# Fewer bias pieces, full-tile transposes, another gate order and one power in a fused attention block

## The diff under test

The orders of the steps stay as they are. The bias of the bank with three regions is written by one product with 512 columns, from a second pair of rows. The transposes of experts 2 and 3 take all 128 rows and become ordinary products with the identity. The context half of the gate sums goes ahead of the half that waits for the transposed x. Both reciprocal roots of a row come from one power over 8 columns, and the second normalized tile is only filled in the 128 columns that are read.

```diff
-        ones_r = sb("ones_r", [P, P], F32R)
+        ones_r = [sb(f"ones_r{k}", [P, P], F32R) for k in range(2)]
...
             def rs(p):
                 pool.wait_ge(x1_ready, 2 * p + 2)
                 wait(pool, x12_ready, 2 * p)
-                own.link(rsqrt(r1[:], mv1[:, :, 1], EPS_X, G))
-                own.link(pool.tensor_tensor(rtmp[:], r1[:], r1[:], ALU.mult))
-                own.link(pool.tensor_tensor(rtmp[:], rtmp[:], mv1[:, :, 1], ALU.mult))
-                own.link(rsqrt(r2[:], rtmp[:], EPS_FFN, G))
-                pool.tensor_scalar(rp1[:], r1[:], 1.0, 1.0, ALU.mult, ALU.add)
-                pool.tensor_tensor(r2[:], r2[:], r1[:], ALU.mult)
-                own.link(pool.tensor_scalar(rtmp[:], mv1[:, :, 0], -1.0, 0.0, ALU.mult, ALU.add))
-                pool.tensor_tensor(off1[:], rtmp[:], r1[:], ALU.mult)
-                pool.tensor_tensor(off2[:], rtmp[:], r2[:], ALU.mult).then_inc(rs_ready, 1)
+                own.mark(pool.tensor_scalar(r12[:, 0], mv1[:, :, 1], 1.0, EPS_X, ALU.mult, ALU.add))
+                own.link(pool.tensor_scalar(r12[:, 1], mv1[:, :, 1], 1.0 + EPS_FFN, EPS_X * EPS_FFN, ALU.mult, ALU.add))
+                r = r12[:].rearrange("p k g -> p (k g)")
+                own.link(pool.tensor_tensor(r, r, minus_half[:, 0:2 * G], ALU.pow))
+                own.mark(pool.tensor_scalar(rp1[:], r12[:, 0], 1.0, 1.0, ALU.mult, ALU.add))
+                own.link(pool.tensor_scalar(neg_mean[:], mv1[:, :, 0], -1.0, 0.0, ALU.mult, ALU.add))
+                own.mark(pool.tensor_tensor(off12[:, 1], neg_mean[:], r12[:, 1], ALU.mult))
+                pool.tensor_tensor(off12[:, 0], neg_mean[:], r12[:, 0], ALU.mult).then_inc(rs_ready, 1)
...
             def xn_step(p, b):
...
-                for g in range(b * T, (b + 1) * T):
-                    ins = pool.tensor_scalar(xn[:, g], xr[p % 2][:, g], r2[:, g:g + 1], off2[:, g:g + 1], ALU.mult, ALU.add)
-                ins.then_inc(xn_ready, 1)
+                for g, n in ((b * T, D), (b * T + 1, P)):
+                    ins = pool.tensor_scalar(xn[:, g, 0:n], xr[p % 2][:, g, 0:n], r12[:, 1, g:g + 1], off12[:, 1, g:g + 1], ALU.mult, ALU.add)
+                ins.then_inc(xn_ready, 1)
...
             def x12(p, b):
+                pool.wait_ge(xn_ready, 2 * p + b + 1)
                 for g in range(b * T, (b + 1) * T):
-                    ins = pool.tensor_scalar(xr[p % 2][:, g], xr[p % 2][:, g], rp1[:, g:g + 1], off1[:, g:g + 1], ALU.mult, ALU.add)
+                    ins = pool.tensor_scalar(xr[p % 2][:, g], xr[p % 2][:, g], rp1[:, g:g + 1], off12[:, 0, g:g + 1], ALU.mult, ALU.add)
...
             def bias(p):
...
-                dve.tensor_tensor(ob_r[F_ROW:F_ROW + 1], ob_raw, ob_r[0:1].bitcast(F32), ALU.subtract)
+                own.link(dve.tensor_tensor(ob_r[F_ROW:F_ROW + 1], ob_raw, ob_r[0:1].bitcast(F32), ALU.subtract))
+                for row in (0, F_ROW):
+                    for lo, hi in ((0, S), (S, S + P), (S + P, D)):
+                        dve.tensor_copy(ob_r[2 * F_ROW + row:2 * F_ROW + row + 1, lo:hi], ob_r[row:row + 1, 0:hi - lo])
...
             def gate(p):
                 dst = bank.free(("gate",), p)
-                pe.wait_ge(xqt_ready, 4 * p + 4)
                 pe.wait_ge(kx_loaded[p % 2], 32 * (p // 2 + 1))
                 if p == 0:
                     pe.wait_ge(gate_ready, 1)
                 for c in range(C):
-                    mm(dst[c * GT:(c + 1) * GT], gate_w[:, c], xq_t[p % 2][:, c].rearrange("p b i -> p (b i)"), True, False)
+                    mm(dst[c * GT:(c + 1) * GT].rearrange("p (b i) -> p b i", b=PB), gate_w[:, C + c], kx_t[p % 2][:, c:PB * C:C], True, False)
+                pe.wait_ge(xqt_ready, 4 * p + 4)
                 for c in range(C):
-                    ins = mm(dst[c * GT:(c + 1) * GT].rearrange("p (b i) -> p b i", b=PB), gate_w[:, C + c], kx_t[p % 2][:, c:PB * C:C], False, True)
+                    ins = mm(dst[c * GT:(c + 1) * GT], gate_w[:, c], xq_t[p % 2][:, c].rearrange("p b i -> p (b i)"), False, True)
...
             def nt(p, k):
...
-                            ins = pe.transpose(dst[:, n:n + TE], xn[0:TE, b * T, (2 + c) * P:(3 + c) * P], ident[0:TE, 0:TE])
+                            ins = mm(dst[:, n:n + TE], xn[:, b * T, (2 + c) * P:(3 + c) * P], ident[:, 0:TE], True, True)
...
             def o(p, k):
...
-                mm(dst[:, 0:n], ones_r[:], ob_r[:, 0:n], True, False)
+                mm(dst[:], ones_r[e][:], ob_r[:], True, False)
...
                 if k == 0:
                     for b in range(PB):
                         late = dst[:, S + b * P:S + (b + 1) * P]
-                        mm(late, ones_r[:], ob_r[:, 0:P], False, False)
                         ins = mm(late, a0[:, S + b * P:S + (b + 1) * P], wo[:, 0, 0:P], False, True)
```

More of the change, by code:

```diff
@@ L219, in xattn_ffn @@
         mv1 = sb("mv1", [P, G, 2])
-        r1, rp1, r2, rtmp, off1, off2 = (sb(n, [P, G]) for n in ("r1", "rp1", "r2", "rtmp", "off1", "off2"))
+        r12, off12 = (sb(n, [P, 2, G]) for n in ("r12", "off12"))
+        rp1, neg_mean = (sb(n, [P, G]) for n in ("rp1", "neg_mean"))
         xn = sb("xn", [P, G, D])
@@ L491, in _ @@
             ob_zeroed = own.mark(dve.memset(ob_r[:].bitcast(F32), 0.0))
-            ones_zeroed = own.mark(dve.memset(ones_r[:].bitcast(F32), 0.0))
+            for k in range(2):
+                ones_zeroed = own.mark(dve.memset(ones_r[k][:].bitcast(F32), 0.0))
             own.after(ones_zeroed)
-            for row in (0, F_ROW):
-                ins = dve.memset(ones_r[row:row + 1].bitcast(F32), 1.0)
+            for k in range(2):
+                for row in (2 * k * F_ROW, (2 * k + 1) * F_ROW):
+                    ins = dve.memset(ones_r[k][row:row + 1].bitcast(F32), 1.0)
             ins.then_inc(dve_zeros, 1)
```

## The computation

```python
x = x + xattn(layernorm(x), ctx, ctx)        # gated causal attention (mLSTM form), 4 heads, head norm
x = x + ffn(layernorm(x))                    # attention over 4 "experts" of 64 rows each, 8 heads

# in ffn, expert e sees and writes only the first m columns
for e in range(4):
    m = 512 // 2 ** e
    xm = layernorm(xe, norm_w, norm_b)[..., :m]
    q, k, v = (xm @ w[:, :m].T + b for w, b in ((q_w, q_b), (k_w, k_b), (v_w, v_b)))
...
    out = attn_out[:, rows_of_e, :m] @ o_w[:m, :m] + o_b[:m]     # padded with zeros to 512, plus x
```

## The kernel as it stood

| what | value |
|---|---|
| time, median of three runs | 471.02 us (471.0 to 472.44) |
| time of the profiled execution | 470.15 us |
| its span | 468.4 us |
| TensorE (PE) busy | 440.6 us, 94% of the span |
| VectorE, ScalarE, GpSimd busy | 286.6, 293.9, 253.6 us |
| TensorE busy from 130 to 360 us | 229.76 of 230 us |
| TensorE and VectorE busy from 44 to 82 us | 32.39 and 37.09 of 38 us |
| TensorE waits for GpSimd's `xn`, whole span | 0.7 us in 2 waits |
| TensorE waits for GpSimd's `x_in` after the first 24 us | 1.2 us in 2 waits |
| GpSimd `xn`, 128 x 512 | 32 of 786 ns in the mean |
| GpSimd power of 128 x 4 | 16 of 1,014 ns in the mean |

### One profiled run, no edit

One profiled execution on the slowest core, in us unless ns is written; L12 is line 12 of the kernel. 1 busy time (PEld: TensorE's weight loads), 2 busy tenths in 40 slices (PEclk: granted clock), 3 DMA queues, 4 the chain that ended last, 5 costly groups with the idle time before them and its releaser, 6 DMA issues.

```text
span 468.4 us, 9253 instructions
## 1 busy us (share of the span) xinstructions
PE 440.6 (94%) x3070; PEld 332.8 (71%) x3070; DVE 286.6 (61%) x836; ACT 293.9 (63%) x801; POOL 253.6 (54%) x434
## 2 busy tenths in 40 slices
PE   2878699999999999999999999999999999999994
PEld 2667477768777778668776777768776878577662
DVE  5468999454467789560478787933367959511222
ACT  2446363599967723797756943776868642696760
POOL 6546296959453276977038654883136147852230
PEclk9999999999999999999999999999999999999999
DMA  8778939121058149020138348200046060000033
GB/s 261 236 251 261 364 98 318 40 92 45 2 156 283 58 135 313 7 89 0 46 116 265 117 127 268 57 1 0 1 152 210 1 181 2 1 1 0 1 92 90
DMA packets 49620, 55.51 MB, mean 119 GB/s; under 512 B 2276, under 2 KB 35108, under 8 KB 49573
## 3 DMA queue, kind: packets, MB, share of 16 engines
q1 hardware_dynamic: 49572, 54.92, 37.2%
HBM read 46.46 MB, written 8.45 MB: 117 GB/s over the span
## 4 chain that ended last, share of the span: by engine, by line
PE 75%; POOL 9%; DVE 8%; issue 2%; DMA 2%; ACT 2%; DVEq 0%; ACTq 0%; POOLq 0%
PE gen L769 58%; PE attn L769 7%; PE gen L922 5%; PE gen L780 2%; DVE xr L596 2%; DVE um L583 2%; POOL x_off L422 1%; POOL u_rs L444 1%; DMA mb<-m_rows 1%; POOL xn L465 1%; DVE stat L602 1%; POOL x_in L429 1%; POOL r L417 1%; DMA x_in<-in_x 1%; POOL prob L478 1%
## 5 line engine op out<-in xcount | busy, mean ns | idle before, releaser
L478 POOL TENSOR_SCALAR prob<-prob,p_inv 128x256 f32<-128x256 f32 x128 | 63.1, 513 | 91.4 <-DVE p_inv L617 91.3
L612 DVE TENSOR_REDUCE neg_max<-attn 128x4 f32<-128x1024 f32 x32 | 39.0, 1220 | 60.6 <-PE attn L769 60.5
L737 ACT ACTIVATE prob<-attn,neg_max 128x256 f32<-128x256 f32 x128 | 59.0, 489 | 10.7 <-DVE neg_max L612 10.5
L769 PE MATMUL gen<-n,wk 128*128 128x256 f32 (+1 forms) x320 | 61.3, 339 | 0.0
L769 PE MATMUL gen<-wv,n 128*128 128x512 f32 x128 | 60.6, 596 | 0.0
L769 PE MATMUL gen<-vx,mb 128*128 128x129 f32 x384 | 52.9, 277 | 2.1 <-DVE mb L542 2.0
L769 PEld LDWEIGHTS gen<-n,wk 128*128 128x128 f32 x320 | 49.2, 191 | 7.5 <-issue 3.9
L769 PEld LDWEIGHTS gen<-vx,mb 128*128 128x128 f32 x384 | 48.0, 192 | 5.8 <-issue 3.1
L643 ACT ACTIVATE prob_t<-gen 128x512 f32<-128x512 f32 x64 | 37.9, 602 | 19.5 <-PE gen L922 19.2
L542 DVE SCALAR_TENSOR_TENSOR mb<-gen,mb 128x384 f32<-128x384 f32 x56 | 30.9, 554 | 30.5 <-PE gen L769 23.4
L643 ACT ACTIVATE um<-gen 128x258 f32<-128x258 f32 x64 | 24.7, 391 | 34.5 <-PE gen L769 34.0
(11 more groups left out here) (115 smaller groups left out, 846.4 us busy)
## 6 DMA issues: line engine op xcount, KB each, us to landing
kx_t<-in_ctx_t SPq DMA_DIRECT2D x16, 512.0 KB, 6.9
vx<-in_ctx SPq DMA_DIRECT2D x32, 256.0 KB, 6.4
mb<-m_rows SPq DMA_DIRECT2D x16, 512.0 KB, 5.7
xr<-in_x SPq DMA_DIRECT2D x8, 1024.0 KB, 6.3
x_in<-in_x SPq DMA_DIRECT2D x14, 512.0 KB, 4.2
out<-xr SPq DMA_DIRECT2D x8, 512.0 KB, 2.8
out<-xr SPq DMA_DIRECT2D x16, 256.0 KB, 3.6
xn<-in_x SPq DMA_DIRECT2D x2, 512.0 KB, 7.0
```

The lines of the kernel that those rows point to most:

```text
L478: ins = pool.tensor_scalar(prob[:, b, s, u], prob[:, b, s, u], p_inv[:, b, j, u, i:i + 1], 1.0, ALU.mult, ALU.mult)
L612: dve.tensor_reduce(neg_max[:, b, j].rearrange("p u i -> p (u i)"), attn[n % 2][:].rearrange("p u (i k) -> p u i k", i=2), AX.X, ALU.max, ...
L737: ins = act.activation(prob[:, b, 2 * j + i, u], attn[n % 2][:, u, i * S:(i + 1) * S], ACT.Exp, bias=neg_max[:, b, j, u, i:i + 1], accum_o ...
L769: return pe.matmul(dst, lhs, rhs, start=first, stop=last, skip_group_check=True)
```

## A guess before measuring

TensorE was taken as the limit from 130 to 360 us, behind a start of waits and a full VectorE from 44 to 82 us. Terms -1.2 + 0.8 - 1.1 - 1.4 + 1.6 = -1.3 us gave 469.7 us, within 467.2 to 472.2.

## On the chip

Change in run time: -0.45%.

| | before | after |
|---|---|---|
| time, median of 7 runs each | 471.02 us (469.76 to 472.44) | 468.80 us (467.93 to 469.24) |
| ratio | | 0.9955, 95% interval 0.9937 to 0.9973 |
| time of the profiled execution | 470.15 us | 468.08 us |
| its span | 468.4 us | 466.3 us |
| TensorE busy | 440.6 us | 440.4 us |

A third wait of TensorE on the tile `xn`, 0.6 us at 19.7 us before and 0.7 us now, is for the second pair's input, which lies in that tile at the start.

A forecast was written before the change was run, and what follows sets the result against it.

The forecast's parts named there:

- GpSimd's shorter work: One power and less normalizing per pair on GpSimd: -1.0 us near 65 and 69 us, -0.4 us near 380 us.
- The gate order: Context half fills the first gate's 0.79 us wait for the last transposed input: -0.8 us, and -0.3 us at the third pair.
- TensorE is full from 130 to 360 us and the start is a chain of waits: TensorE limits from 130 to 360 us, waits chain before 82 us; VectorE is full from 44 to 82 us.
- Fewer bias pieces: One 512-column bias product per bank on TensorE; only fixed parts go, about 0.15 us per pair, 1.2 us in all.
- The quarter transposes as products: Two quarter transposes on TensorE become four passes: about 0.05 us lost, 16 times, +0.8 us.
- Six copies on VectorE: Six more one-row copies, some 1.8 us inside VectorE's full stretch; about 1.6 us should come out at TensorE near 89 us.
- the strongest way to slower: Copies cost 2.5 us, faster GpSimd is absorbed behind VectorE's chain, new products take full passes: 473.0 us; slower by over 0.3%: 0.13.

## Looking back

### Why the prediction came out right, and which of its terms did not

The time fell from 471.02 to 468.80 us, 2.2 us, where 1.3 us and 469.7 us had been forecast. **The main cause is two shortened chains. The gate sums no longer wait for the last transposed input; and GpSimd's shorter work lets VectorE through about 1 us faster near 62 to 65 us and has the normalized tile ready before TensorE wants it near 380 us.** The gate order alone took the kernel from 471.14 to 469.85 us (ratio 0.9976, 0.9959 to 0.9992), GpSimd's single power and smaller tile alone to 469.69 us (0.9961, 0.9944 to 0.9979). The parts that act on TensorE's own work gave about nothing together: its busy time is 440.6 us before and 440.4 us after. The sum came out near the measured time partly by luck, since several of its terms were off and their errors partly cancelled.

- **That TensorE is full from 130 to 360 us and the start is a chain of waits** was right. In the profiled executions, which both had a granted clock of 1.00 from 13 to 466 us, TensorE was 1.35 us ahead of the kernel before at its wait near 58 us, 1.0 us ahead at 129.9 us, 1.1 us at 348 us, 1.8 us at 384 us, and 2.1 us at the end. With the gate order alone the lead near 58 us was 0.7 us. Part of the 1.35 us may be scatter of the start: the first gate sum of kernels whose code is the same up to there comes up to 1.35 us apart.
- **The gate order, forecast at 1.1 us**, was right. From the second batch's transposes to the first gate sum it took 4.55 us before and takes 3.70 us now, 0.85 us less, and the third gate's wait of 0.29 us is gone; alone the order was worth 1.1 us by its ratio (0.0024 x 471).
- **GpSimd's shorter work, forecast at 1.4 us** (1.0 near 65 and 69 us, 0.4 near 380 us), measured 1.8 us by its ratio (0.0039 x 471, interval 1.0 to 2.6), but about half of it came by another path. TensorE's waits of 0.22 us for the normalized tile and 0.76 us for `x_in` near 65 and 69 us are gone, and most of that time comes back as a longer wait for the next `x_in` near 88 us: 0.42 us before, 1.00 us with this part alone, 1.06 us in the changed kernel. What stays there is VectorE's, which the forecast left out. Its cast and subtraction of one row took 905 and 1,140 ns beside GpSimd's normalizing and 398 and 681 ns once that ended earlier, about 1.0 us inside VectorE's full stretch, of which 0.8 us reached TensorE. The Trainium skill, "SBUF — State Buffer", section "Who interferes with whom", says that a VectorE instruction with two inputs in SBUF contends with a GpSimd instruction that reads SBUF, and that in VectorE's two-port modes the engine that issues first holds the pair of ports they share for its whole instruction while the other blocks; these rows agree, though they do not show which port was held. Near 380 us it was as forecast: the wait of 0.46 us is gone, and the tile is complete at 377.2 us where TensorE takes it up at 378.5. The saving on GpSimd itself was smaller than listed: one power over 8 columns takes 1.64 us against two of 1.01 us over 4, and a tile of 128 columns 0.45 us against 0.79 us for 512.
- **Fewer bias pieces, forecast at 1.2 us**, was over-sized. The bank had three pieces, not four as the forecast says. It took 1.73 us with them (one of 256 columns, two of 128, and the products between them counted in) and takes 1.63 us with one of 512: 0.1 us a pair, 0.8 us at most. With the bias part alone TensorE's lag behind the kernel before shrank by as much, from 4.3 us at 93 us to 3.5 us at 454 us.
- **The quarter transposes as products, forecast at a loss of 0.8 us**, was about right in size, but not evenly spread as the forecast has it. In four pairs the step takes 1.01 us instead of 0.99: two quarter transposes held 0.27 us and the products hold 0.39 us, but the full transpose ahead of them falls from 0.20 to 0.11 us. In the other four pairs the products of 64 rows that follow had begun while the last quarter transposes were still under way; now they begin behind the full-tile products, and the two steps together take 2.33 us instead of 2.07. That is 1.1 us of TensorE's time in all. With this part alone TensorE's lag grew from 1.8 us at 93 us to 2.5 us at 454 us; the kernel's time, 1.0005 (0.9990 to 1.0020), is too coarse to show it.
- **Six copies on VectorE, forecast to cost 1.6 us at TensorE**, was near for the part alone, without the clock, and too high for the changed kernel. TensorE's stretch from its wait near 58 us to its wait near 88 us shows it:

| kernel | stretch between the two waits |
|---|---|
| before | 30.99 us |
| gate order alone | 30.93 us |
| GpSimd's shorter work alone | 30.20 us |
| bias part alone | 32.49 us |
| change without its bias part | 30.20 us |
| whole change | 31.09 us |

The copies cost 1.5 us alone and 0.9 us beside GpSimd's shorter work. Alone, TensorE's wait at the end of the stretch grew from 0.42 to 2.05 us, and the granted clock behind it fell to 0.73, which stretched ten passes from 1.91 to 3.56 us: together 473.51 us (ratio 1.0046, 1.0027 to 1.0064). That is close to the 473.0 us named as the strongest way to slower, in which the clock has no part. In the changed kernel the copies' 0.9 us and the products' 0.8 us cancel: without the whole bias part the change gave 0.9966 (0.9947 to 0.9986) against 0.9955 with it.

So the parts do not add up when each is taken alone: by their ratios they gave -1.1, -1.8, +2.2 and +0.2 us, -0.5 us in sum, and -2.2 us together. Most of the difference is the bias part, whose copies are dearer alone and bring a fall of the clock with them, which the changed kernel's trace does not have.

What stays open is the clock's share. Of 61 executions of the kernel before, 44 had a mean granted clock below 0.997 and took 471.75 us in the median, the other 17 took 469.94 us; all seven of the changed kernel had 0.997 or more. Read that way, 1.1 us of the 2.2 are the change's own (469.94 to 468.80 us) and the rest is a clock that falls less often, perhaps because the waits behind which it falls are shorter. But this sorts executions, it does not intervene. Against it stand the two profiled executions, both without a fall before 466 us, which lie 2.1 us apart, and the two kernels with six products put into the wait near 33 us, which lie 2.3 us apart (470.73 and 468.45 us), also when the former's executions below 0.997 are left out. Those products gave the kernel before no clear gain (0.9986, 0.9965 to 1.0008), and in its trace the clock fell behind the next long wait instead. The change without its bias part had 9 of 12 executions below 0.997, for which the traces show no reason. That the two chains shorten the time does not hang on this: in both groups, above and below 0.997, the gate order alone (by 0.75 and 1.0 us) and GpSimd's shorter work alone (by 1.2 and 1.6 us) were faster than the kernel before.

### What to carry to other kernels

Where one engine is full for most of the span, look for the gain in the stretch in which it is not: a filled wait ahead of the first long chain and an earlier third gate gave 1.1 us, sixteen removed bias products inside the full stretch 0.8 us. Count removed products by the time from one start to the next, not by their own length, when their columns stay, and look at every neighbour of a step that is replaced: the new transposes cost 0.02 us in four pairs and 0.26 us in the other four. When a wait goes, look whether the next one grows by as much. Price small steps on VectorE with what GpSimd does beside them, and try parts of a change together as well as alone: here one part lost 2.2 us alone and nothing next to its neighbour.

### What the runs showed of the hardware that was not expected

One-row steps of 512 elements on VectorE took 905 and 1,140 ns beside GpSimd's 128 x 512 normalizing and 398 and 681 ns once that was over and GpSimd ran steps of 128 x 2 elements. The other way round, a GpSimd step on 128 x 2 elements took 5.44 us in every trace while VectorE ran a row of `um` and `xr` steps, against 0.18 us near 61 us.

A float32 pass of 64 columns costs as much as one of 128: four took 0.39 us (381.05 to 381.44), and six of 129 columns 0.59 us (131.64 to 132.23 before). Products of 64 rows began before transposes of 64 rows ahead of them had ended (204.96 against 205.06 us before), which made the two steps 0.26 us shorter than with full-tile products ahead.

TensorE's granted clock differed between executions of one kernel: behind a wait near 33 us it stayed at 1.00 in the traces with waits of 1.0 to 2.0 us and fell in those with 2.3 to 2.5 us, but also in the one with 1.89 us (the change without its bias part, 0.76 from 34 to 40 us). Near 58 us a wait of 1.97 us left it at 1.00 in the kernel before, and behind one of 1.98 us it fell in that kernel with the six products. The first products of the launch vary as well: the 14 warming passes at 10.9 us took 2.34 us in the trace before, 2.61 us in the one after and 3.20 us with the transposes alone, where 14 such passes take 1.73 us later on.
